# Repricing TensorE's changes of use in the planner that orders an eight-core transformer kernel, and drawing the order anew

## The diff under test

Only the planner is changed; every instruction of the kernel stays, and the engines may issue them in another order.

- A change of TensorE's use costs 0.10 to a fill, 0.105 to probabilities times values and 0.20 to an ordinary ("full") matmul task, instead of 0.10 for all; `turn_max` counts as use "values". Most full tasks have 0.10 to 0.11 taken off their own cost (`proj` and `v` also have a lower cost per tile).
- A fill of one bank keeps only its own half of the rows busy; after `LANE` = 0.11 us another single fill may start on the other half.
- A new field of `Dice`, `single`, lets a single fill be put off when at least 1, 2 or 3 banks of scores are open (9 in stretches without a turn: never).
- `TURNS` has 55 other numbers, and with the new field a number has another meaning.

The diff, without those of the cost changes that repeat the same pattern:

```diff
--- before.py
+++ after.py
@@ -75,7 +75,7 @@
 
 HOP = 0.04
 TAIL = {"PE": 0.17, "ACT": 0.12, "DVE": 0.08, "POOL": 0.03, "SP": 0.0}
-SWITCH = 0.10
+SWITCH = {"fill": 0.10, "values": 0.105, "full": 0.20}
 TABLE = 1.42
 RUN = 3
 KEEP = 2
@@ -84,12 +84,13 @@
 OWN = HT // 2
 
 
+LANE = 0.11
 STRETCH = 12.5
 TURNS = (
-    453834, 501439, 733323, 605026, 0, 0, 424109, 0, 0, 0, 544849, 0, 0, 502875, 0, 64596,
-    0, 13871, 901668, 63884, 641676, 195767, 0, 385286, 129365, 0, 0, 347742, 335590, 683408, 91042, 881169,
-    465484, 495837, 952638, 0, 886527, 469901, 0, 208995, 315926, 10115, 0, 925163, 0, 634373, 100439, 545195,
-    40672, 620683, 0, 781470, 875307, 0, 175323,
+    0, 837587, 807335, 805655, 0, 361150, 740162, 192674, 0, 0, 0, 0, 0, 121852, 848691, 0,
+    280820, 0, 0, 0, 860449, 0, 0, 808734, 0, 624703, 762889, 0, 939593, 0, 549167, 0,
+    527188, 0, 443998, 0, 257315, 732426, 952539, 0, 756890, 0, 0, 426530, 0, 384771, 533532, 600378,
+    583599, 88168, 0, 685843, 850154, 422887, 642194,
 )
 
 
@@ -276,6 +277,7 @@
 
 
     SHARES, RUNS, STARVED, KEEPS = (0.03, 0.06, 0.12, 0.25), (0, -1, 1, 0), (2, 2, 3, 1), (0, 0, 1, -1)
+    SINGLES = (9, 3, 2, 1)
 
     def __init__(self, turns):
         self.turns, self.stretch = turns, -1
@@ -284,9 +286,11 @@
     def take(self, turn):
         self.turn = self.value = turn
         self.share, self.run, self.starved, self.keep = 0.0, RUN, 2, KEEP
+        self.single = 9
         if turn:
             self.share, self.run = self.SHARES[turn % 4], RUN + self.RUNS[turn // 4 % 4]
             self.starved, self.keep = self.STARVED[turn // 16 % 4], KEEP + self.KEEPS[turn // 64 % 4]
+            self.single = self.SINGLES[turn // 256 % 4]
 
     def pass_to(self, now):
 
@@ -342,6 +346,7 @@
         self.open = {"score": 0, "turned": 0}
         self.turn_of = {"score": 0, "turned": 0}
         self.mode, self.fills = None, 0
+        self.lanes, self.lane_next = [0.0, 0.0], 0.0
         self.table, self.left = None, len(self.tasks)
         self.events = {0.0}
         for task, d in self.tasks.items():
@@ -355,9 +360,13 @@
             now = max(now, soonest)
             self.dice.pass_to(now)
             for e in self.ENGINES:
-                while self.free_at[e] <= now + 1e-9 and self.issue(e, now):
+                while (self.free_at[e] <= now + 1e-9 or e == "PE" and self.half_free(now)) and self.issue(e, now):
                     pass
         return max(self.free_at.values())
+
+    def half_free(self, now):
+
+        return self.lane_next <= now + 1e-9 and min(self.lanes) <= now + 1e-9
 
     def offer(self, task):
         d = self.tasks[task]
@@ -422,10 +431,16 @@
     def issue_tensor(self, can, now):
         free = sum(b[0] <= now + 1e-9 for b in self.banks_free)
         pick = self.next_fill(can, free)
+        if pick and len(pick) == 1 and self.open["score"] + self.open["turned"] >= self.dice.single:
+            pick = None
         starved = self.open["score"] + self.open["turned"] < self.dice.starved
         if pick and self.dice.turned_over():
             starved = not starved
-        if not (pick and (starved or 0 < self.fills < self.dice.run)):
+        filling = pick and (starved or 0 < self.fills < self.dice.run)
+        if self.free_at["PE"] > now + 1e-9:
+            if not filling or len(pick) > 1 or self.lanes[self.tasks[pick[0]]["half"]] > now + 1e-9:
+                return False
+        if not filling:
             same = {t for t in can if self.tasks[t]["mode"] == self.mode}
             others = [t for t in can if self.tasks[t]["half"] is None and (free or not self.tasks[t]["takes"])]
             others.sort(key=lambda t: (self.tasks[t]["rank"][0] - self.dice.keep * (t in same), self.tasks[t]["rank"][1]))
@@ -435,21 +450,29 @@
                 d = self.tasks[task]
                 if d["takes"]:
                     self.lodge(task, now)
-                begin = now + (SWITCH if self.mode != d["mode"] else 0.0)
+                begin = now + (SWITCH[d["mode"]] if self.mode != d["mode"] else 0.0)
                 self.mode, self.fills = d["mode"], 0
-                self.free_at["PE"] = begin + d["cost"]
+                self.free_at["PE"] = self.lane_next = begin + d["cost"]
+                self.lanes = [self.lane_next] * 2
                 self.finish(task, begin, begin + d["cost"] + TAIL["PE"])
                 return True
         if not pick:
             return False
-        begin = now + (SWITCH if self.mode != "fill" else 0.0)
+        begin = now + (SWITCH["fill"] if self.mode != "fill" else 0.0)
         self.mode, self.fills = "fill", self.fills + 1
         for t in pick:
             self.lodge(t, now)
             self.open[t[0]] += 1
             self.turn_of[t[0]] += 1
         cost = max(self.tasks[t]["cost"] for t in pick)
-        self.free_at["PE"] = begin + cost
+        if len(pick) == 1:
+            self.lanes[self.tasks[pick[0]]["half"]] = begin + cost
+            self.free_at["PE"], self.lane_next = max(self.lanes), begin + LANE
+            self.events.add(self.lane_next)
+            self.events.add(min(self.lanes))
+        else:
+            self.free_at["PE"] = self.lane_next = begin + cost
+            self.lanes = [self.lane_next] * 2
         for t in pick:
             self.finish(t, begin, begin + cost + TAIL["PE"])
             self.order["PE"].remove(t)
@@ -554,7 +577,7 @@
                 add("ACT", ("copy", k, f), act_cost(W) + 0.09, [("hidden", k, f)], 0, signals=("emptied",), frees=("hidden", k, f))
             add("ACT", ("gelu", k), act_cost(FT * W), [("copy", k, f) for f in range(FT)], 0, signals=("gelu",), table="gelu")
             for t in range(nt):
-                add("PE", ("ffn2", k, t), 0.97, [("gelu", k)] + ([("ffn2", k, t - 1)] if t else []), 0,
+                add("PE", ("ffn2", k, t), 0.865, [("gelu", k)] + ([("ffn2", k, t - 1)] if t else []), 0,
                     signals=("full",) if t == nt - 1 else (), takes=t == 0)
             add("DVE", ("add", k, "ffn2"), dve_cost(W), [("ffn2", k, nt - 1), ("bias2", k)], 1, signals=("added",),
                 frees=("ffn2", k, 0))
@@ -625,7 +648,7 @@
             signals=("max_step", "max_ready"))
         if u.first or u.later:
             add("POOL", ("sum_up", n), 0.15, [("split", n)], 1, signals=("summed",))
-        add("PE", ("turn_max", n), 0.06, [("split", n)], 1, signals=("ring_full",), takes=True)
+        add("PE", ("turn_max", n), 0.06, [("split", n)], 1, signals=("ring_full",), takes=True, mode="values")
         add("DVE", ("max_out", n), 0.13, [("turn_max", n)] + ([("max_rows", n - 2)] if n >= 2 else []), 0, signals=("ring_free",),
             frees=("turn_max", n))
         add("SP", ("max_rows", n), 0.6, [("max_out", n)] + ([("exp", n - TEAMS, len(u.st) - 1)] if u.later else []), 0, lands=2.1)
...
@@ -773,15 +796,15 @@
-        item(("m_turn", b), 0.03 + 0.11 * OWN, [("mixed", b)], ("m_copy", b))
+        item(("m_turn", b), 0.15, [("mixed", b)], ("m_copy", b))
         add("ACT", ("m_copy", b), act_cost(OWN * P), [("m_turn", b)], 0, signals=("emptied",), frees=("m_turn", b))
-        item(("m_proj", b), 0.27 * OWN, [("m_copy", b)], ("resid", b))
+        item(("m_proj", b), 0.22 * OWN, [("m_copy", b)], ("resid", b))
         add("DVE", ("resid", b), dve_cost(OWN * P), [("m_proj", b), ("m_bias", b)], 1, signals=("resid",), frees=("m_proj", b))
-        item(("e_logit", b), 0.2, [("e_copy", b)], ("route", b))
+        item(("e_logit", b), 0.1, [("e_copy", b)], ("route", b))
...
```

More of the change, by code:

```diff
@@ L539, in make_plan @@
             x_ready = [("stats", before, "second", t) for t in range(nt)] if l == 0 else [("add", before, "ffn2")]
-            item(("turn", k), 0.03 + 0.11 * nt, [("normalise", g) for g in sorted({u.stack for u in team})] + behind, ("copy", k, "turn"))
+            item(("turn", k), 0.11 * nt - 0.07, [("normalise", g) for g in sorted({u.stack for u in team})] + behind, ("copy", k, "turn"))
             add("ACT", ("copy", k, "turn"), act_cost(W), [("turn", k)], 0, signals=("emptied",), frees=("turn", k))
@@ L545, in make_plan @@
             add("POOL", ("bias", k), pool_cost(W), x_ready + was + weights, 3, signals=("bias",))
-            item(("proj", k), 0.06 + 0.24 * nt, [("copy", k, "turn")] + weights, ("add", k, "proj"))
+            item(("proj", k), 0.01 + 0.217 * nt, [("copy", k, "turn")] + weights, ("add", k, "proj"))
             add("DVE", ("add", k, "proj"), dve_cost(W), [("proj", k), ("bias", k)], 1, signals=("added",), frees=("proj", k))
             add("POOL", ("bias2", k), pool_cost(W), [("add", k, "proj")], 3, signals=("bias2",))
-            item(("turn_norm", k), 0.03 + 0.11 * nt, norm(k, "first", nt, [("add", k, "proj")]), ("copy", k, "turn_norm"))
+            item(("turn_norm", k), 0.11 * nt - 0.07, norm(k, "first", nt, [("add", k, "proj")]), ("copy", k, "turn_norm"))
             add("ACT", ("copy", k, "turn_norm"), act_cost(W) + 0.17, [("turn_norm", k)], 0, signals=("emptied",),
```

(20 more changed lines are left out.)

## The computation

```python
for i in range(4):                       # 16 heads of 8, causal mask + ALiBi
    xn = layer_norm(x, ln1_w[i], ln1_b[i])
    x = x + mha(xn, mask, Wi, bi, Wo, bo)
    xn = layer_norm(x, ln2_w[i], ln2_b[i])
    h = gelu(xn @ ffn1_w[i].T + ffn1_b[i])
    x = x + (h @ ffn2_w[i].T + ffn2_b[i])
x = layernorm(x0 + layer_norm(x, final_w, final_b))
x = layernorm(x + ternary_ffn(x))        # silu gate, two gelu layers of 512
x = layernorm(x + differential_attention(x))   # a1 @ v1 - lv * (a2 @ v2)
x = layernorm(x + switch_moe(x))         # 8 experts, the routed one kept
```

## Baseline

| | before |
|---|---|
| median of 3 runs | 754.9 us (752.79 to 756.01) |
| profiled execution, its own time | 755.07 us |
| its span, slowest core (all cores) | 752.9 us (747.9 to 752.9) |
| TensorE busy | 724.1 us, 96% of the span |
| VectorE busy | 607.6 us, 81% |
| ScalarE busy | 564.0 us, 75% |
| GpSimd busy | 207.9 us, 28% |
| mean granted TensorE clock, by core | 0.978 to 0.988 |

### Profiler output for the unedited kernel

How to read it: one execution, slowest core, us unless ns; L and a number is a source line. 1 busy time by engine, 2 the same in 40 slices (tenths; PEclk the granted TensorE clock), 3 DMA queues, 4 the chain that set the end, 5 groups by cost and what they waited for, 6 DMA issues and landing times.

```text
span 752.9 us, 20613 instructions; the slowest of 8 cores (747.9 to 752.9 us)
## 1 busy us (share of the span) xinstructions
PE 724.1 (96%) x8060; PEld 441.0 (59%) x8060; DVE 607.6 (81%) x1509; ACT 564.0 (75%) x1104; POOL 207.9 (28%) x325
## 2 busy tenths in 40 slices
PE   8899999999999999999999999998998989999996
PEld 7555555655555665556565554654866633344996
DVE  4789999988999997999998899964365789993543
ACT  3258898889897889888898988897455557679643
POOL 2213363222421521613322431330112311321000
PEclk9779999999999999999999999999999979999999
DMA  8356223010100301010301020020104220000000
GB/s 174 88 140 178 74 55 94 2 48 3 47 2 9 86 20 31 17 34 9 86 6 45 8 70 2 10 81 13 57 6 113 57 65 2 2 2 2 1 9 7
DMA packets 38557, 33.05 MB, mean 44 GB/s; under 512 B 6976, under 2 KB 33600, under 8 KB 38208
## 3 DMA queue, kind: packets, MB, share of 16 engines
q1 hardware_dynamic: 37600, 30.97, 15.9%
q10 hardware_dynamic: 864, 0.79, 0.5%
HBM read 16.23 MB, written 0.26 MB: 22 GB/s over the span
## 4 chain that ended last, share of the span: by engine, by line
PE 74%; DVE 12%; ACT 6%; issue 5%; DMA 1%; POOL 1%; SPq 0%; POOLq 0%; DVEq 0%; ACTq 0%
PE psum L1457 18%; PE psum L1399 12%; PE psum L1412 9%; DVE parts L1888 7%; PE psum L1428 4%; ACT probs L1750 4%; PE psum L1511 4%; PE psum L1519 4%; PE psum L1581 2%; PE psum L1583 2%; PE psum L1543 2%; PE psum L1482 2%; PE psum L1582 2%; PE psum L1663 2%; PE psum L1570 2%
## 5 line engine op out<-in xcount | busy, mean ns | idle before, releaser
L1750 ACT ACTIVATE probs<-psum 128x512 f32<-128x512 f32 (+1 forms) x736 | 374.1, 598 | 74.5 <-PE psum L1412 39.8
L1888 DVE TENSOR_REDUCE parts<-psum 128x4 f32<-128x512 f32 (+1 forms) x704 | 399.9, 617 | 31.7 <-PE psum L1399 19.1
L1399 PE MATMUL psum<-k_buf,q_buf 64*128 64x512 bf16 (+3 forms) x896 | 201.5, 341 | 4.1 <-DMA q_buf<-q_part 1.6
L1412 PE MATMUL psum<-q_buf,k_buf 64*128 64x256 bf16 (+3 forms) x1408 | 196.5, 275 | 2.7 <-DVE parts L1888 0.9
L1457 PE MATMUL psum<-probs,v_aug 128*18 128x256 f32 (+3 forms) x2816 | 192.4, 386 | 3.6 <-ACT probs L1750 3.0
L1399 PEld LDWEIGHTS psum<-k_buf,q_buf 64*128 64x128 bf16 x896 | 63.2, 94 | 96.4 <-issue 31.5
L1428 PE MATMUL psum<-eye,later 64*128 64x128 bf16 (+1 forms) x1280 | 113.3, 208 | 0.0
L1457 PEld LDWEIGHTS psum<-probs,v_aug 128*18 128x18 f32 x2816 | 64.5, 97 | 69.4 <-issue 25.8
L1412 PEld LDWEIGHTS psum<-q_buf,k_buf 64*128 64x128 bf16 x1408 | 74.7, 95 | 43.0 <-issue 11.5
L1428 PEld LDWEIGHTS psum<-eye,later 64*128 64x128 bf16 x1280 | 84.1, 96 | 20.0 <-issue 2.0
L1263 POOL TENSOR_TENSOR o_rec<-o_sum,minus_one 128x16 f32<-128x16 f32 (+1 forms) x15 | 53.7, 3582 | 37.4 <-DVE o_sum L1923 37.2
(11 more groups left out here) (197 smaller groups left out, 948.6 us busy)
## 6 DMA issues: line engine op xcount, KB each, us to landing
q_buf<-q_part SPq DMA_DIRECT2D x60, 64.0 KB, 2.1
k_buf<-k_part SPq DMA_DIRECT2D x30, 128.0 KB, 2.4
q_buf<-q_part SPq DMA_DIRECT2D x24, 128.0 KB, 2.6
k_buf<-k_part SPq DMA_DIRECT2D x48, 64.0 KB, 2.1
f<-in_layer_f SPq DMA_DIRECT2D x8, 256.0 KB, 3.6
th<-in_tern_h SPq DMA_DIRECT2D x2, 1024.0 KB, 6.6
f<-in_moe_w SPq DMA_DIRECT2D x8, 256.0 KB, 4.1
th<-in_moe_w SPq DMA_DIRECT2D x8, 256.0 KB, 3.3
```

The lines of the kernel that those rows point to most:

```text
L1399: mm = nc.tensor.matmul(b[:, col:col + m], queries_of(u)[rows, pair, r * P:(r + 1) * P], k_buf[rows, u.layer % 2, pair, kb * HALF:kb * HAL ...
L1412: mm = nc.tensor.matmul(b[:, col:col + w], k_buf[rows, u.layer % 2, pair, j * P:(j + 1) * P], queries_of(u)[rows, pair, c0:u.W], start=beg ...
L1750: nc.scalar.activation(probs[:, at % PROBS, 0:u.seen(i)], b, ACT.Exp).then_inc(A["exp_done"], 1)
L1888: taken = nc.vector.tensor_reduce(parts[:, r, h, c:c + m // P], b[:, col:col + m].rearrange("p (c k) -> p c k", k=P), op=ALU.max, axis=AX.X)
```

## Forecast, written ahead of the run

The prediction took TensorE to bound the kernel. It summed 6.5 us gained by TensorE, 1 us taken back and 0.5 us gained behind 550 us to 6 us, so 749 us, range 741 to 757.

## Measured

The edit cost 0.85% of the run time.

The changed kernel takes 761.95 us (median; the fastest run 759.7 us) against 754.9 us: ratio 1.0085, 95% interval 1.0067 to 1.0103. Ratios are taken over the executions in which neither half of the cores ran at a lowered clock, five of the seven of the changed kernel. The forecast was 749 us, faster. The profiled execution took 760.06 us; its cores span 754.7 to 758.2 us, where those of before span 747.9 to 752.9 us.

What follows compares the result with a forecast made beforehand.

Steps and rivals of the forecast that it cites:

- TensorE bounds the kernel: Whole kernel: TensorE holds 74% of the chain that ended last and is busy 99.56 of 100 us in the causal layers.
- 6.5 us for fewer unpaired banks and fewer changes of use: TensorE's gain under the new order: 3.5 us from avoided changes of use plus 3 us from pairing single banks.
- 15 more banks as paired: Fills of score banks on TensorE: 15 more single banks overlap one on the other half, 0.2 us each, 3 us gained.
- 35 avoided changes of use: TensorE, among several hundred changes of use: the new order avoids 35 at 0.1 us each, 3.5 us gained.
- what is given back in the full stretches: Full stretches, VectorE busy 91.36 of 100 us: some banks come back late, 1 us of TensorE's gain lost.
- the stretches behind 550 us: Later, less full stretches: could go either way, with real idle time to gain; counted as 0.5 us gained.
- strongest way to the other side: VectorE or ScalarE runs dry, or the less full tail lengthens; kernel ends at 760 us; slower by over 0.5%: 0.14.

## Afterwards

### Why the prediction was wrong

The forecast was 749 us, with a chance of 0.58 for faster; the measured time is 761.95 us, ratio 1.0085 to the kernel before, outside the range of 741 to 757 us.

**Main cause.** The newly drawn order lets TensorE wait longer in the last third of the kernel, behind about 500 us (last causal block, ternary feed-forward, differential attention, experts): 21.4 us instead of 13.4 behind 490 us, medians of the cores. Behind these waits TensorE's clock falls to half for 3.4 us at a time: 13.7 us instead of 3.4 between 48 and 740 us. With the new order up to 500 simulated us and the old one behind, the kernel took 753.55 us (ratio 0.9985, 0.9967 to 1.0003); with the old order first and the new one behind, 765.41 us (1.0130). With the changed order untouched and ten of its waits filled by multiplications with zeros, it took 755.25 us (1.0010), though the waits were no shorter. So the lower clock behind the waits makes some 5 of the 6.4 us that the median core lost; 4.5 came back when it was kept up. The waits themselves (8.0 us more behind 490 us, 2.9 before) outweigh by a little the 9.9 us that the new order saves while TensorE works.

**Right: TensorE bounds the kernel, and the new order uses it better while it works.** The prediction gave 6.5 us for fewer unpaired banks and fewer changes of use. At full clock TensorE's fills fell from 254.2 to 246.9 us and its other work from 456.1 to 453.5 us, 9.9 us together.

**Right in sign, wrong in its parts.** It took 15 more banks as paired, at 0.2 us each. The written orders have 190 fills of one bank instead of 296 and 641 pairs instead of 588, so 106 fewer single banks, and the 7.3 us saved make 0.07 us for each. (They hold 1472 banks, where the prediction counted 1536; no term of its sum rests on that.) The price was too high, and the likely reason is that a single fill already overlapped its neighbour: in the kernel before, a single fill takes 0.21 us when the next is a single fill on the other half of the rows, and 0.32 us when probabilities times values come next (means at full clock). Of the 35 avoided changes of use few were there: 676 changes before and 666 now if `turn_max` counts as use "values", 712 and 708 if it counts as a use of its own. What saved the 2.6 us of other work was not isolated.

**Too small: what is given back in the full stretches.** It allowed 1 us; between 48 and 490 us idle time rose by 1.8 us, and by 1.1 us more in the start-up. The new order brought little there on the whole: put before the old tail, it took 2.2 us off the median core.

**The step that failed: the stretches behind 550 us, booked as 0.5 us gained.** Behind 490 us TensorE waited 8.0 us more, 4.7 of them behind 550 us, and the lower clock behind such waits cost some 5 us, more than all that was saved. The prediction had read the idle time there as room to gain, and had no term for the clock. It did name a lengthened tail as its strongest way to the other side, at 760 us, but gave it a chance of only 0.14, and told it by its waits alone. Two things were at hand and not used. Even in the kernel before, each window of 50 us behind 500 left TensorE 2 to 5 us short, so an order has room to lose there that it lacks in the full stretch. And the granted clock of before was 0.90 in the window from 600 to 650 us on its slowest core: there it fell behind a wait of 0.93 us, and on six cores it fell behind one of 2.12 us, so waits should have been priced above their own length.

**Why such an order was chosen** can be told in part, from the planner's own arithmetic, which is not a measurement. The changed planner puts its order at 734.7 simulated us. Replaying both orders under the new prices gives about 734.1 for the old order and 734.3 for the new one: by its own measure the redrawn order is no better, it only does better up to 500 (2 to 3 us ahead) and worse behind. And the planner has no term for the clock, so it cannot see the part that came to some 5 us. Which of the change's parts (new prices, overlapping single fills, single fills put off, other turns) led to this tail was not tried and stays open; the `TURNS` are one draw of many, and another could have had another tail.

The Trainium skill ("TensorE: Matmul & The Clock Gate", section "HAM oscillation — how this bites in real kernels") tells of a kernel whose waits for data between bursts of matmuls throw the clock back to 1.2 GHz. It puts the cost at half of the time spent there. The traces agree on both, for waits on VectorE and ScalarE: 10.1 us more at half clock in the changed kernel, and 4.5 us gained on the median core when ten of the waits were filled.

### What to carry to other kernels

When an order is redrawn for an engine that is 96% busy, ask first for the stretches where it is not full: where it is busy 99.5 of 100 us the new order idled 1.8 us more (48 to 490 us), in the tail 8.0 us more. Price a wait of TensorE at its length plus the slow stretch that may follow (here 1.6 us each), and look at the granted clock of the kernel before to see whether it stands at that edge. A wait that can't be avoided can be filled with matmuls on zeros in the bank already held: 46 of them, of about 0.25 us each, took back nearly all of a 0.85% loss.

### What the runs showed of the hardware

- A wait shorter than the 3.4 us at half clock behind it can be enough: the clock fell behind a wait of 2.52 us, and on core 7 also behind waits of 1.35 and 0.75 us with two transposes between them. The same waits do not always do it: the clock fell near 524 us on cores 1 and 7, near 540 us on cores 0, 2, 3, 5 and 6, and at neither place on core 4, all with the same instruction stream. And in the kernel before a wait of 2.12 us was followed by a fall on six cores and not on cores 2 and 7. Core 7 of before, matmuls 0.23 us apart right behind it:

```profile
577.63 0.47 PE L1581 MATMUL psum<-g_hi,th_hi 128*128 128x512 f32 x1 [2.12 <-DVE g_lo L2046]
577.94 0.40 PE L1582 MATMUL psum<-g_lo,th_hi 128*128 128x512 f32 x1
578.17 0.39 PE L1583 MATMUL psum<-g_hi,th_lo 128*128 128x512 f32 x1
```

- The granted clock had two levels only, 1.0 and 0.5. At 0.5 matmuls of 512 columns started 0.43 us apart, at 1.0 0.23 us apart, and between 48 and 740 us each fall lasted 3.4 or 6.8 us.
- Multiplications with zeros kept the clock up like other work: with 46 of them the falls between 500 and 650 us vanished on every core.
